# A four-layer gated cross-attention stack: the second attention's mask added by VectorE instead of TensorE, its softmax weights scaled by GpSimd

### What does this kernel compute?

```python
    x = x + jnp.tanh(g_xattn[1]) * _L1_xattn_ref(_layernorm(x, axis=-1), ctx_768, ..., mask_1x1xSxS2_bk0)

def _L1_xattn_ref(x, context, ln_gamma, ln_beta, Wq, Wkv, Wo, bo, mask):     # 16 heads of 64
    xn = (x - mu) * jax.lax.rsqrt(var + LN_EPS) * ln_gamma + ln_beta
    q, k, v = xn @ Wq, ...                                                    # k, v from the context
    dots = jnp.einsum('bhnd,bhmd->bhnm', q, k) * scale
    dots = jnp.where(mask, dots, -jnp.inf)
    attn = jax.nn.softmax(dots, axis=-1)
    out = jnp.einsum('bhnm,bhmd->bhnd', attn, v)
    return out @ Wo + bo
```

### What was edited?

For l == 1 the mask products are gone. The scores of unit i+1 are made in iteration i. VectorE adds the mask while it reads the scores from PSUM and writes the sum to an SBUF buffer of two slots (SM, laid over VT, which grows by one slot); the PSUM banks are free again after that add instead of after the exponentials. The maximum and the exponentials read SM. The scaling of the exponentials (two products of 128x512 and 128x104) moves to GpSimd, the reciprocal stays on VectorE. The preparation of the second attention's tiles starts one unit sooner, and GpSimd's part of it is spread over three iterations of each four.

```diff
-    VT = sb("VT", [P, 3, B, KPAD])
+    VT = sb("VT", [P, 4, B, KPAD])
...
     def pe_scores(pe, l, t, g):
-        pe.wait_ge(S["exps"], u + 1)
+        if l == 1 and u - UNIT0[1] >= 2:
+            pe.wait_ge(S["masked"], u - UNIT0[1] - 1)
+        else:
+            pe.wait_ge(S["exps"], u + 1)
...
-            mm = pe.matmul(dst, lhs, G[l % 2][:, t // TPB, h:h + 2, :], start=True, stop=(l != 1))
-            if l == 1:
-                mm = pe.matmul(dst, identb, maskb[:, t % TPB, :].unsqueeze(1).to_broadcast([P, 2, KEYS]),
-                               start=False, stop=True)
+            mm = pe.matmul(dst, lhs, G[l % 2][:, t // TPB, h:h + 2, :], start=True, stop=True)
...
+    SM = VT[:, :, :, :].rearrange("p n b k -> p (n b k)")[:, 0:8 * KEYS].rearrange("p (s h k) -> p s h k", s=2, h=4)
+
+    def dve_mask(dve, l, t, g):
+        u = UNIT0[l] + UNITS[l] * t + g
+        if u == UNIT0[1]:
+            dve.wait_ge(S["mask_ready"], 1)
+        dve.wait_ge(S["scores"], u + 1)
+        dve.wait_ge(S["exps"], u + 1)
+        dve.tensor_tensor(SM[:, u % 2, :, :].rearrange("p (i h) k -> p i h k", i=2),
+                          psum[:, 2 * (u % 2):2 * (u % 2) + 2, 0:2 * KEYS].rearrange("p i (h k) -> p i h k", h=2),
+                          maskb[:, t % TPB, :].unsqueeze(1).unsqueeze(1).to_broadcast([P, 2, 2, KEYS]), ALU.add).then_inc(S["masked"], 1)
 
     def dve_max(dve, l, t, g):
...
         if l == 1:
+            dve.wait_ge(S["masked"], u - UNIT0[1] + 1)
+            last = dve.tensor_reduce(nmr[:, u % 2, :], SM[:, u % 2, :, :], AX.X, ALU.max, negate=True)
...
     def act_exp(act, l, t, g, half):
-            a = act.activation(E[:, u % 2, j, 0:KEYS], sview(u)[j // 2][:, (j % 2) * KEYS:(j % 2 + 1) * KEYS], ACT.Exp,
+            src = SM[:, u % 2, j, :] if l == 1 else sview(u)[j // 2][:, (j % 2) * KEYS:(j % 2 + 1) * KEYS]
+            a = act.activation(E[:, u % 2, j, 0:KEYS], src, ACT.Exp,
...
     def dve_norm(dve, l, t, g):
         dve.reciprocal(rr[:, u % 2, :], rs[:, u % 2, :]).then_inc(S["recips"], 1)
...
+        if l != 1:
+            norm(dve, u)
+
+    def norm(eng, u):
+        eng.wait_ge(S["recips"], u + 1)
+        eng.wait_ge(S["pt_psum"], u + 1)
         r = rr[:, u % 2, :].unsqueeze(2)
+        eng.tensor_tensor(NM[:, u % 2, :, :], E[:, u % 2, :, 0:P], r.to_broadcast([P, 4, P]), ALU.mult)
+        eng.tensor_tensor(NR[:, u % 2, :, 0:KEYS - P], E[:, u % 2, :, P:KEYS], r.to_broadcast([P, 4, KEYS - P]), ALU.mult).then_inc(S["probs"], 1)
...
     def pool_a(pool, l, t):
+        pool_ln(pool, ln_index(l, t))
+        if l != 1:
+            pool_xbias(pool, l, t)
+
+    def pool_a1(pool, l, t):
         if l == 1:
+            pool_ln(pool, ln_index(l, t) + 1)
+
+    def pool_a2(pool, l, t):
+        if l == 1:
+            pool_xbias(pool, l, t)
...
     def prepare(eng, kind, layers, i):
-        for p in ([i % 4] if per == 4 else (3, 2, 1, 0)):
-            at, tile = divmod(i // 4 + 1 if per == 4 else i + 5 - p, TILES)
+        if per == 4:
+            steps = [((i + at) % 4, l, (i + at) // 4 + 1 - at * TILES) for at, l in enumerate(layers)]
...
+                if kind == "pool":
+                    (pool_a, pool_a1, pool_a2, nothing)[p](eng, l, tile)
...
     def attention(layers, eng, kind, first, last):
+            if kind == "pool" and 1 <= i < n + 1 and us[i - 1][0] == 1:
+                norm(eng, UNIT0[1] + i - 1 - UNITS[0] * TILES)
             if kind == "pe":
-                if 0 <= i < n:
+                if 0 <= i < n and us[i][0] != 1:
                     pe_scores(eng, *us[i])
+                if 0 <= i + 1 < n and us[i + 1][0] == 1:
+                    pe_scores(eng, *us[i + 1])
...
             if kind == "dve":
...
                     dve_norm(eng, *us[i - 1])
+                if 0 <= i + 1 < n and us[i + 1][0] == 1:
+                    dve_mask(eng, *us[i + 1])
```

More of the change, by code:

```diff
@@ L192, in build @@
              "stats", "mvs", "ves", "rstds", "lnout", "fstats", "fmvs", "fves", "frstds", "flnout", "f0_upd", "f3_upd", "rwt_sb", "xt_psum", "xt_sb", "q_psum", "q_sb",
-             "scores", "rawmax", "negmax", "exps", "recips", "probs", "pt_psum", "pt_sb", "pv", "xbias", "xupd",
+             "scores", "masked", "rawmax", "negmax", "exps", "recips", "probs", "pt_psum", "pt_sb", "pv", "xbias", "xupd",
              "f8", "f8b", "f8t_psum", "f8t_sb", "f0_psum", "f0_16", "f0_b",
@@ L535, in pe_scores @@
                 pe.wait_ge(S["g_sb"], KV0[l + 1])
-                if l == 1:
-                    pe.wait_ge(S["mask_ready"], 1)
         lhs = (qT if l >= 2 else xT)[:, t % 2, :]
@@ L541, in pe_scores @@
             h = 4 * g + 2 * i
-            mm = pe.matmul(dst, lhs, G[l % 2][:, t // TPB, h:h + 2, :], start=True, stop=(l != 1))
-            if l == 1:
-                mm = pe.matmul(dst, identb, maskb[:, t % TPB, :].unsqueeze(1).to_broadcast([P, 2, KEYS]),
-                               start=False, stop=True)
+            mm = pe.matmul(dst, lhs, G[l % 2][:, t // TPB, h:h + 2, :], start=True, stop=True)
         mm.then_inc(S["scores"], 1)
+    SM = VT[:, :, :, :].rearrange("p n b k -> p (n b k)")[:, 0:8 * KEYS].rearrange("p (s h k) -> p s h k", s=2, h=4)
[8 more added lines that the diff above has]
+                          maskb[:, t % TPB, :].unsqueeze(1).unsqueeze(1).to_broadcast([P, 2, 2, KEYS]), ALU.add).then_inc(S["masked"], 1)
     def dve_max(dve, l, t, g):
         u = UNIT0[l] + UNITS[l] * t + g
-        dve.wait_ge(S["scores"], u + 1)
         dve.wait_ge(S["exps"], u + 1)
-        last = dve.tensor_reduce((nmr if l == 1 else nm)[:, u % 2, :].rearrange("p (i h) -> p i h", i=2),
-                                 psum[:, 2 * (u % 2):2 * (u % 2) + 2, 0:2 * KEYS].rearrange("p i (h k) -> p i h k", h=2), AX.X, ALU.max, negate=True)
+        if l != 1:
+            dve.wait_ge(S["scores"], u + 1)
+            last = dve.tensor_reduce(nm[:, u % 2, :].rearrange("p (i h) -> p i h", i=2),
+                                     psum[:, 2 * (u % 2):2 * (u % 2) + 2, 0:2 * KEYS].rearrange("p i (h k) -> p i h k", h=2), AX.X, ALU.max, negate=True)
         if l == 1:
+            dve.wait_ge(S["masked"], u - UNIT0[1] + 1)
+            last = dve.tensor_reduce(nmr[:, u % 2, :], SM[:, u % 2, :, :], AX.X, ALU.max, negate=True)
             last.then_inc(S["rawmax"], 1)
@@ L575, in dve_norm @@
         dve.reciprocal(rr[:, u % 2, :], rs[:, u % 2, :]).then_inc(S["recips"], 1)
-        dve.wait_ge(S["recips"], u + 1)
-        dve.wait_ge(S["pt_psum"], u + 1)
+        if l != 1:
[3 more added lines that the diff above has]
+        eng.wait_ge(S["pt_psum"], u + 1)
         r = rr[:, u % 2, :].unsqueeze(2)
-        dve.tensor_tensor(NM[:, u % 2, :, :], E[:, u % 2, :, 0:P], r.to_broadcast([P, 4, P]), ALU.mult)
-        dve.tensor_tensor(NR[:, u % 2, :, 0:KEYS - P], E[:, u % 2, :, P:KEYS], r.to_broadcast([P, 4, KEYS - P]), ALU.mult).then_inc(S["probs"], 1)
+        eng.tensor_tensor(NM[:, u % 2, :, :], E[:, u % 2, :, 0:P], r.to_broadcast([P, 4, P]), ALU.mult)
+        eng.tensor_tensor(NR[:, u % 2, :, 0:KEYS - P], E[:, u % 2, :, P:KEYS], r.to_broadcast([P, 4, KEYS - P]), ALU.mult).then_inc(S["probs"], 1)
     def pe_turn(pe, l, t, g):
@@ L659, in pool_a @@
     def pool_a(pool, l, t):
-        n = ln_index(l, t)
-        pool_ln(pool, n)
+        pool_ln(pool, ln_index(l, t))
+        if l != 1:
+            pool_xbias(pool, l, t)
+    def pool_a1(pool, l, t):
         if l == 1:
-            pool_ln(pool, n + 1)
-        pool_xbias(pool, l, t)
+            pool_ln(pool, ln_index(l, t) + 1)
+    def pool_a2(pool, l, t):
+        if l == 1:
+            pool_xbias(pool, l, t)
     def pe_xT(pe, l, t):
@@ L725, in prepare @@
         per = UNITS[layers[0]]
-        for p in ([i % 4] if per == 4 else (3, 2, 1, 0)):
-            at, tile = divmod(i // 4 + 1 if per == 4 else i + 5 - p, TILES)
-            if 0 <= at < len(layers):
-                l = layers[at]
+        if per == 4:
+            steps = [((i + at) % 4, l, (i + at) // 4 + 1 - at * TILES) for at, l in enumerate(layers)]
+        else:
+            steps = [(p, layers[0], i + 5 - p) for p in (3, 2, 1, 0)]
+        for p, l, tile in steps:
+            if 0 <= tile < TILES:
                 if kind == "dve":
                     (dve_a_stats, dve_a_apply, dve_a_apply2, nothing)[p](eng, l, tile)
-                if kind == "pool" and p == 0:
-                    pool_a(eng, l, tile)
+                if kind == "pool":
+                    (pool_a, pool_a1, pool_a2, nothing)[p](eng, l, tile)
                 if l == 2 and p == 3 and tile >= 2:
```

### Where does the old version spend its time?

One profiled execution on the slowest core, in us unless ns is written; L12 is line 12 of the kernel. 1 busy time (PEld: TensorE's weight loads), 2 busy tenths in 40 slices (PEclk: granted clock), 3 DMA queues, 4 the chain that ended last, 5 costly groups with the idle time before them and its releaser, 6 DMA issues.

```text
span 516.8 us, 11138 instructions
## 1 busy us (share of the span) xinstructions
PE 487.5 (94%) x3962; PEld 341.0 (66%) x3962; DVE 340.3 (66%) x957; ACT 271.7 (53%) x955; POOL 104.4 (20%) x231
## 2 busy tenths in 40 slices
PE   8999799999999999999899999997999988999986
PEld 3555478888888888877533344696867664666663
DVE  1465578888888888888454443567884545677644
ACT  2665687787877778767300121414875332353431
POOL 1000111211223322410110001625220011154332
PEclk9999999999999999999999999999999999999999
DMA  8900400000000000000000000000000000000000
GB/s 241 358 14 2 163 1 1 2 2 2 3 0 2 2 0 3 1 1 1 1 0 1 1 1 0 1 1 1 1 1 1 2 1 0 3 3 3 3 23 20
DMA packets 5285, 11.21 MB, mean 22 GB/s; under 512 B 912, under 2 KB 3312, under 8 KB 4848
## 3 DMA queue, kind: packets, MB, share of 16 engines
q1 hardware_dynamic: 4416, 9.88, 5.9%
q10 hardware_dynamic: 816, 0.64, 0.4%
HBM read 9.99 MB, written 0.52 MB: 20 GB/s over the span
## 4 chain that ended last, share of the span: by engine, by line
PE 75%; DVE 8%; ACT 7%; issue 4%; POOL 3%; DMA 1%; SPq 0%; POOLq 0%; DVEq 0%; ACTq 0%
PE psum L542 13%; PE psum L609 11%; PE psum L589 6%; PE psum L1086 5%; PE psum L1505 3%; PE psum L1093 3%; PE psum L1428 3%; PE psum L610 3%; PE psum L1415 3%; PE psum L1041 2%; ACT VOR L347 2%; PE psum L1597 2%; PE psum L1640 2%; PE psum L1277 1%; DMA w_sb<-in_w 1%
## 5 line engine op out<-in xcount | busy, mean ns | idle before, releaser
L567 ACT ACTIVATE E<-psum,nm 128x154 f32<-128x154 f32 x288 | 110.2, 395 | 48.7 <-DVE nm L557 24.8
L542 PE MATMUL psum<-G,xT 128*128 128x308 f32 x256 | 82.2, 428 | 1.8 <-ACT E L567 1.0
L609 PE MATMUL psum<-VOM,PT 128*128 128x128 f32 x576 | 76.4, 275 | 0.5 <-DVE X L628 0.4
L609 PEld LDWEIGHTS psum<-VOM,PT 128*128 128x128 f32 x576 | 70.0, 192 | 1.0 <-DVE X L628 1.0
L567 ACT ACTIVATION_READ_ACCUMULATOR E<-psum,nm 128x1 f32 x288 | 60.4, 210 | 0.0
L579 DVE TENSOR_TENSOR NM<-E,rr 128x512 f32<-128x512 f32 x72 | 50.0, 694 | 2.5
L596 ACT ACTIVATE PT<-psum 128x640 f32<-128x640 f32 x72 | 50.6, 703 | 1.6 <-PE psum L590 1.6
L542 PEld LDWEIGHTS psum<-G,xT 128*128 128x128 f32 x256 | 41.9, 190 | 12.0 <-issue 6.1
L589 PE MATMUL psum<-cf_sb,NM 128*128 128x128 f32 x288 | 43.8, 274 | 4.0 <-ACT PT L596 3.2
L589 PEld LDWEIGHTS psum<-cf_sb,NM 128*128 128x128 f32 x288 | 33.8, 140 | 19.4 <-issue 9.1
L213 POOL TENSOR_SCALAR ve<-mv 128x1 f32<-128x1 f32 x40 | 7.8, 196 | 159.2 <-DVE mv L209 158.4
(11 more groups left out here) (270 smaller groups left out, 943.5 us busy)
## 6 DMA issues: line engine op xcount, KB each, us to landing
w_sb<-in_w SPq DMA_DIRECT2D x1, 2056.0 KB, 7.3
w_sb<-in_w SPq DMA_DIRECT2D x1, 1610.0 KB, 13.5
w_sb<-in_w SPq DMA_DIRECT2D x7, 192.0 KB, 7.0
w_sb<-in_w SPq DMA_DIRECT2D x4, 256.0 KB, 7.0
w_sb<-in_w SPq DMA_DIRECT2D x1, 1024.0 KB, 10.5
cb_sb<-in_cbf SPq DMA_DIRECT2D x1, 992.0 KB, 15.7
X<-in_x SPq DMA_DIRECT2D x1, 512.0 KB, 12.7
rows_sb<-in_rows ACTq DMA_DIRECT2D x1, 396.0 KB, 4.7
```

The lines of the kernel that those rows point to most:

```text
L542: mm = pe.matmul(dst, lhs, G[l % 2][:, t // TPB, h:h + 2, :], start=True, stop=(l != 1))
L567: a = act.activation(E[:, u % 2, j, 0:KEYS], sview(u)[j // 2][:, (j % 2) * KEYS:(j % 2 + 1) * KEYS], ACT.Exp, bias=nm[:, u % 2, j:j + 1], ...
L609: pe.matmul(o, PT[:, u % 2, j, :], VOM[l % 2][:, t // TPB, 4 * g + j, :], start=(g == 0 and j == 0), stop=False)
```

### What were the times without the change?

| what | value |
|---|---|
| time, median of 3 runs | 520.08 us (518.64 to 520.41) |
| the profiled execution's own time | 518.57 us |
| its span in the trace | 516.8 us |
| granted TensorE clock, mean | 0.998 |
| busy: TensorE, VectorE, ScalarE, GpSimd | 487.5, 340.3, 271.7, 104.4 us |
| mask products (L544) run from | 146.8 to 245.7 us |

### What was predicted before the run?

The prediction took TensorE to bound the second attention: 8.3 us of mask work saved, less 1.5 us for stalls, gives 6.8 us, so 520.1 - 6.8 = 513.3 us, 8 times in 10 between 508 and 520.5.

### What happened to the run time?

The edit cost 2.4% of the run time.

The changed kernel took 532.58 us (median; 530.54 to 533.29) against 519.48 us of the kernel before in the same comparison: a ratio of 1.0245, 95% interval 1.0209 to 1.0282. It is slower by about 13 us.

The account below looks back on a forecast made before the run.

Parts of the forecast that it names:

- TensorE bounds the stage, so what it sheds is gained: Second attention: TensorE busy all 26.00 us of the middle stretch, so removing its mask work saves 8.3 us.
- The saving: Second attention: mask costs TensorE about 0.26 us a unit (3.07 against 2.81 us), 8.3 us over 32 units.
- The loads: Second attention, per unit: VectorE from 2.60 to about 2.5 us, GpSimd from 0.90 to 2.35 us; both under 2.81.
- a later scaling would be hidden: GpSimd, second attention: scaling about 0.5 us longer should be hidden, as the turning of the weights comes an iteration later.
- the allowance of 1.5 us for stalls: 1.5 us off the saving for units with the gate's powers on GpSimd or most feed-forward work on VectorE.
- The way to the other side that was named: GpSimd's pair slowed to 2.4 us, GpSimd bounding at 3.3 us a unit: near 527.5 us; slower by over 0.3%: 0.13.

### Why was the prediction wrong?

The forecast was 513.3 us, faster than the kernel before; the time was 532.6 us, slower than its 519.5 us.

**The main cause was a part of the change that the forecast did not price.** The preparation of the second attention's tiles moved one unit sooner. That put its transpose into the same iteration as the feed-forward transposes of earlier tiles, and all of them go through PSUM bank 6. In its program order TensorE waits at the second transpose until ScalarE has copied the first, and ScalarE does that only after the exponentials of a unit: six waits of 1.4 to 2.6 us, 11.5 us in all. With this move alone, and mask and scaling as before, the kernel took 531.7 us, against 519.4 us for the kernel before: 12.4 of the 13.1 us that the whole change cost. With the feed-forward transposes moved one unit sooner, out of the same iteration (and the one product for the similarity norm one unit later), the changed kernel fell from 532.6 to 523.3 us, and the kernel with the move alone from 531.7 to 522.3 us. So 9.3 and 9.4 us went with the shared bank. What is left in both, 3 to 4 us, is no more than one tile lost, in which this last edit put a long power of the similarity norm behind two others on GpSimd: 16.45 and 17.08 us for the tile, against 12.53 us before. The diff showed the move, and the kernel's code showed the shared bank; the forecast compared durations and loads, asked only where the new operations go, and so put the move at nothing.

**The step "TensorE bounds the stage, so what it sheds is gained" failed.** In the changed kernel TensorE was busy 22.5 of 26 us in the middle of the second attention. The bound went over to a loop of waits through ScalarE, TensorE and VectorE: exponentials, copy of the transpose, TensorE's next transposes and products, X update, maximum, exponentials. A tile took 13.5 us in its steady part, against 12.07 us.

**The saving was also too large.** The mask's products were put at 0.26 us a unit, 8.3 us in all, from two single distances between products with the values. Over whole tiles, from X update to X update, the first attention takes 11.25 us and the second 12.07 us, so 0.82 us a tile or 0.21 us a unit, and 6.6 us in eight tiles. What came of it once the bank was out of the way was 0.28 us a tile: 11.80 us with the mask on VectorE and the scaling on GpSimd, 12.08 us with both as before, each with the transposes moved. TensorE's busy time in that tile went from 12.08 to 11.44 us, so what it shed was 0.64 us a tile or 5.1 us in eight. The rest of the 0.64 us went into waits; in the chain of waits GpSimd stands there, which in one iteration of four has two layer norms' powers ahead of the scaling.

**The loads were sized well.** VectorE's add was put at 0.83 us and took 0.78 us; GpSimd's scaling at 1.04 + 0.41 us and took 1.04 + 0.36 us. In the changed kernel no engine was full. Averages could not show the failure, as it was one of order.

**That a later scaling would be hidden held only while the bank set the pace.** In the changed kernel TensorE waited for the scaling for 1.5 us in all, and the chain of waits holds no work of GpSimd between 140 and 262 us. Putting the scaling back on VectorE made that kernel slower, 544.9 us, so GpSimd was the better place. With the transposes moved apart, TensorE's waits for the scaling were 4.5 us, 2.8 us of them in the tile with the similarity norm's power of 2.9 us, so the allowance of 1.5 us for stalls was too small there. Two early tiles of the changed kernel took 17.0 and 16.3 us, against 12.65 and 12.53 us before. On their chain stand waits of 2.6 us for the copy, TensorE's products at a lower clock (in the first of them four score products 2.11 us, against 1.04 us in a steady tile) and VectorE's operations one behind the other, but not that power. How much each of these took was not separated.

**The way to the other side that was named was the wrong one.** It was that GpSimd's products run slower beside a busy VectorE, 2.4 us for the pair of a unit, and that GpSimd becomes the bound. They were not slowed: the pair took 1.40 us, and its 128x512 product 1042 ns, the same as the one of that shape before.

### What carries over to other kernels?

When a change moves a stage's preparation by a step, list what else lands in that step and shares a buffer or PSUM bank with it, before any durations are summed. Here one shared bank made TensorE wait for a copy that ScalarE had placed behind a unit's exponentials, 1.4 to 2.6 us each time, and TensorE's later work waited behind. A saving on a full engine is worth only as much as the next bound allows; read that bound as the time of a whole repeating block, not as one distance.

### What did the runs show of the hardware?

VectorE's layer norm products (tensor_scalar, 128x128) took 0.31 to 0.35 us in every instance of the kernel before, and 0.60 to 1.21 us in the kernel after where GpSimd's 128x512 scaling ran at the same time. The timelines of VectorE and of GpSimd in the kernel after show one:

```profile
194.04 0.92 DVE L219 TENSOR_SCALAR xn<-X,mv,rstd 128x128 f32<-128x128 f32 x1
```

```profile
193.84 1.04 POOL L598 TENSOR_TENSOR NM<-E,rr 128x512 f32<-128x512 f32 x1
```

It began 0.2 us after GpSimd's product and ended 0.08 us after that product's end. VectorE's maximum (0.79 to 0.80 us) and its add from PSUM (0.76 to 0.79 us) beside the same kind of product were hardly stretched: without one they took 0.74 to 0.79 us and 0.79 to 0.80 us. The Trainium skill, SBUF — State Buffer, section "Who interferes with whom", says that a tensor_scalar of VectorE can be in a mode that needs the port pair shared with GpSimd, and that the first to start holds it for its whole instruction. This pair agrees with the second part (0.92 us against 0.34 us); which mode the instruction was in no run here shows. In one other pair VectorE's product starts first in the trace, at 259.82 us against 259.91 us, and it is stretched all the same, to 1.21 us, while GpSimd's takes 1.04 us as elsewhere; so by the starts in the trace the first did not hold the ports there.

TensorE's clock fell behind one of its longest waits, 2.57 us up to 170.08 us. Busy time and granted clock (third figure from the end of each row) of the kernel after:

```profile
165.00:170.00 5.00, 1.96 (x16) 1.75 (x16) 2.90 (x8) 3.89 (x15) 2.15 (x5) 1.00 0.01 2
170.00:175.00 5.00, 4.92 (x22) 4.09 (x23) 1.95 (x7) 2.26 (x9) 4.25 (x3) 0.66 0.00 0
```

After a stretch in which TensorE was busy for 1.96 of 5 us, the granted clock of the next was 0.66, so part of it ran at the lower level of 1.2 instead of 2.4 GHz, and a unit's score products there took 2.26 us, against 1.20 us for those of the next unit (timeline):

```profile
170.30 2.26 PE L543 MATMUL psum<-G,xT 128*128 128x308 f32 x4
...
174.76 1.20 PE L543 MATMUL psum<-G,xT 128*128 128x308 f32 x4
```

In the kernel before, the clock stayed at 1.00 in both stretches. So this wait was paid twice, once as idle time and once in slower products.
